# QKV products as one fp32 matmul instead of three rounded ones, in an eight-core LSTM and local-attention kernel

## The chip, the cores and the metric

The kernel runs on all eight cores of one Trainium2 chip, two dies of four cores. Every core runs the same program on its own stretch of the sequence, and nothing is exchanged between cores. The time is the device time of the slowest core in microseconds (us). Each core has five engines: PE (TensorE, matmuls), DVE (VectorE), ACT (ScalarE), POOL (GpSimd) and SP (SyncE, which here only starts DMA transfers). They run side by side and wait for each other by semaphores.

## The reference, cut to what matters

An LSTM runs over the sequence, then six layers of local attention and feed-forward with shifted tokens:

```python
def attn_layer(x, Wqkv, qs, ksc, Wo):
    qkv = x @ Wqkv                                  # (n, 256) @ (256, 3072)
    q, k, v = jnp.split(qkv, 3, -1)
    ...                                             # l2norm, scales, rotary tables
    out = local_attention(q, k, v)                  # 16 heads of 64, windows of 64
    return out.transpose(0, 2, 1, 3).reshape(b, n, INNER) @ Wo
for i in range(DEPTH):                              # DEPTH = 6
    x = attn_layer(shift_tokens(x), Wqkv[i], q_scale[i], k_scale[i], Wo[i]) + x
    x = ffn_layer(shift_tokens(x), ln_g[i], ln_b[i], W1[i], b1[i], W2[i], b2[i]) + x
return x_in + x
```

All of it is float32. The change is about `x @ Wqkv` alone.

## The kernel before, in words

The program has two stages in one block, so that an engine goes from the first to the second without a barrier.

**The LSTM stage** cuts the sequence into 32 segments that run side by side, 72 steps (`STEPS`) one after the other. A step is a chain PE, ACT, DVE, ACT, DVE: products with `wh` (line 334), three tanh, cell and state, and a transpose of the new state (`hT`, line 477), which starts the next step. Beside it PE multiplies the inputs with `wx` (line 346). SP issues the transfers of later weights after given steps (`prefetch`).

**The layer stage** works on tiles of 128 tokens. A core does 24 tiles in six layers, fewer in later layers. Of 22 tiles the attention and feed-forward are computed ("asks"); of the other two, the first tiles of layers 1 and 3, only K and V are needed by their neighbour. The `Wqkv` of a layer is cut into six pieces of 512 columns (`PIECES`): 0 and 2 are Q, 1 and 3 are K, 4 and 5 are V. A whole tile needs all six, the other kind (called `k` in the code) four. Each piece is two products of a 128x128 block of `x` with a 128x512 block of weights (k = 1 and 0, the two halves of the 256 input columns), so there are 140 pieces and 280 products.

Work goes by slots (`passes`). In a slot every engine runs a fixed list, written out by hand, for four tiles at once: `y`, whose Q, K and V are made; `x`, the asking tile before it, whose attention and first feed-forward half are done; `p`, the one before that, whose last product `w2_rows` (line 1054) is done; and, in two slots, `k`, a K-and-V tile ahead of `y`. On PE the QKV products (`qkv`, line 897) stand between the steps of the attention of `x`.

**The QKV product before the change.** A product is three matmuls of the type float32r with 128x512 results that add up in one PSUM bank: `x_high` with `wq_high`, `x_high` with `wq_low`, and `x_low` with `wq_high`. Both operands are therefore split in two. For `x`, ACT writes the rounded `x_high` (line 191), then POOL subtracts to get `x_low` (line 194), once a tile. For the weights, SP loads each piece of 128x1024 into one of four places of `wq_stage`; ACT writes `wq_high` (line 1562), DVE subtracts to get `wq_low` (line 1569), and then the place is free again. The six pieces of layer 0 are split in quarters during LSTM steps 16 to 43. The 30 pieces of layers 1 to 5 are split in the slots about the change of layer, after the last tile of the old layer has used the piece (`split_w`, `renewed`): three pieces as "early" and three as "late" ones where the next tile asks, all six early where the next tile is a `k` tile. PE waits for the semaphores of `x_low` and, in the first tiles of a layer, of `wq_low`.

Of the kernel before, what the change touches and what calls it, by code (L numbers as in the profile page):

```python
# [6 lines left out]
F32R = mybir.dt.float32r  # L7
# [22 lines left out]
STAGES = 4  # L30
# [43 lines left out]

SPLITS, QUARTERS = 16, 4
# [97 lines left out]
class Shared:  # L173


    def __init__(self, nc, sb, sem, xa, edge, consts_in, CONSTS):
        self.nc, self.xa, self.edge, self.consts_in, self.CONSTS = nc, xa, edge, consts_in, CONSTS
        self.xb = sb("xb", [P, KT * (SPAN + 2)])
        self.x_high, self.x_low = (sb(name, [P, 3, KT, TILE], F32R) for name in ("x_high", "x_low"))
# [5 lines left out]
        self.high_done, self.low_done = Count(sem("high_done"), lambda tile: (1,)), Count(sem("low_done"), lambda tile: (1,))  # L185
# [23 lines left out]
def lstm_stage(nc, block, sb0, sem0, steps_in, Wx, Wh, small_in_dram, shared, prefetch, pieces_of_w):  # L209
# [5 lines left out]
    with ExitStack() as ctx:  # L215
# [40 lines left out]
        blanked, ended, again_edged, again_high, again_low = sem("blanked"), sem("ended"), sem("again_edged"), sem("again_high"), sem("again_low")  # L256
# [27 lines left out]
        def _(pool):  # L284
# [25 lines left out]
            shared.high_done.wait(pool, TILES[0], 1)  # L310
            shared.low_done.inc(shared.low_part(TILES[0]))
            pool.wait_ge(flag_set, 1)
            apart_ = pool.value_load(flag[0:1, 0:1], min_val=0, max_val=1)
            with pool.If(apart_ > 0):
                shared.low_done.wait(pool, TILES[0], 1)
# [7 lines left out]
                pool.wait_ge(again_high, 1)  # L323
                shared.low_part(TILES[0]).then_inc(again_low, 1)
                pool.wait_ge(again_low, 1)

        @block.tensor
        def _(pe):
# [53 lines left out]
            with where_apart(nc, pe, apart_, past):  # L382
# [10 lines left out]
                pe.wait_ge(again_low, 1)  # L393

        @block.scalar
        def _(act):
# [26 lines left out]
            shared.high_done.inc(shared.high_part(TILES[0]))  # L423
            act.wait_ge(flag_set, 1)
            apart_ = act.value_load(flag[0:1, 0:1], min_val=0, max_val=1)
            with act.If(apart_ > 0):
# [7 lines left out]
                shared.high_part(TILES[0]).then_inc(again_high, 1)  # L434
                act.wait_ge(again_high, 1)

        @block.vector
        def _(dve):
# [64 lines left out]
            for t in range(STEPS):  # L503
# [7 lines left out]
                if t - SPLITS - QUARTERS in range(PIECES * QUARTERS):  # L511
                    pieces_of_w.split_low(dve, *divmod(t - SPLITS - QUARTERS, QUARTERS))
# [50 lines left out]
def layer_stage(nc, block, sb0, sem0, shared, consts, weights, dram, out):  # L563
# [3 lines left out]
    with ExitStack() as ctx:  # L567
# [3 lines left out]
        def sem(name):  # L571
# [3 lines left out]
        xa, xb, edge, zeros, x_high, x_low, kT, power, u = (shared.xa, shared.xb, shared.edge, shared.zeros, shared.x_high, shared.x_low,  # L575
                                                            shared.kT, shared.power, shared.u)
        high_done, low_done = shared.high_done, shared.low_done
        pieces_of_w, wo_, w1_, w2_, wo_in, w1_in, w2_in = weights
        Wo, W1, W2 = dram
        wq_high, wq_low = pieces_of_w.high, pieces_of_w.low  # L580
# [143 lines left out]
        def renewed(tile, late):  # L724


            if tile is None or not tile.last or tile.final:
                return []
            early = range(3) if TILES[tile.i + 1].asks else range(PIECES)
            return [c for c in range(PIECES) if (c not in early) == late]  # L730

# [3 lines left out]

        def ahead_of(l):

            return l * PIECES + STAGES
# [25 lines left out]
        def _(pool):  # L764
            def split_x(tile):

                high_done.wait(pool, tile, 1)
                low_done.inc(shared.low_part(tile))

# [61 lines left out]
            def slot(p, x, y, k):  # L831
# [24 lines left out]
                for tile in behind(y):  # L856
                    split_x(tile)
# [4 lines left out]
        def _(pe):  # L862
# [20 lines left out]
            def qkv(y, c, k):  # L883

                if k == 1:
                    if c == y.pieces[0]:
                        low_done.wait(pe, y, 1)
                    if y.first or y.first_asks:
                        pe.wait_ge(pieces_of_w.low_done, y.l * PIECES + c + 1)
# [6 lines left out]
                for n, (x_part, w_part) in enumerate(((x_high, wq_high), (x_high, wq_low), (x_low, wq_high))):  # L896
                    ins = nc.tensor.matmul(mm[bank(y, c)][:, :], x_part[:, place, k, :], w_part[:, c, k, :], start=(k == 1 and n == 0), stop=(k == 0 and n == 2))  # L897
# [227 lines left out]
        def _(act):  # L1125
# [6 lines left out]
            def split_x(tile):  # L1132
# [4 lines left out]
                low_done.wait(act, tile, 1, back=3)  # L1137
                high_done.inc(shared.high_part(tile))

            def split_w(tile, places, late=False):  # L1140

                for c in renewed(tile, late)[places]:
                    pe_mm.wait(act, tile, c + 1)
                    pieces_of_w.split_high(act, (tile.l + 1) * PIECES + c)
# [99 lines left out]
            def slot(p, x, y, k):  # L1244
# [3 lines left out]
                split_w(x, slice(0, 1), late=True)  # L1248
# [496 lines left out]
```

## Time and profile before

| | us |
|---|---|
| median of 3 runs (960.24 to 964.82) | 962.32 |
| the profiled execution's own time | 963.0 |
| its span on the slowest core, core 5 | 961.2 |
| spans of the eight cores | 956.2 to 961.2 |
| PE busy (share of the span) | 842.8 (88%) |
| DVE busy | 639.5 (67%) |
| ACT busy | 653.6 (68%) |
| POOL busy | 464.1 (48%) |
| a 512 KB load of `wq_stage`, from issue to landing (page, part 6) | 4.0 |

The granted TensorE clock was 0.988 to 0.995 of 2.4 GHz on all cores. A matmul's recorded duration holds its way through the array, in which the next one already runs; how long PE needs for one in a row of them is read from start to start. An fp32 matmul stands in the trace as two records of matmul and weight load each, a float32r matmul as one. An fp32 transpose is one record too.

### The profile page before, as it was taken

The numbers are of one execution on the slowest core, as the hardware profiler recorded it, in microseconds if no ns is written. First come the engines' busy times: TensorE is split into PE (matmuls) and PEld (weight loads), VectorE is DVE, ScalarE is ACT, GpSimd is POOL, SyncE is SP. The second block draws the span as 40 slices with busy tenths as digits, with TensorE's granted clock in tenths as the row PEclk, the third lists the DMA queues.
The fourth block names the chain that finished last, engine by engine and source line by source line (L and its number), as shares of the span: only waits on it lengthen the run. The fifth ranks groups of instructions, "written<-read, shape, count | busy, mean of one in ns | idle before, by whom it ended". The sixth has DMA issues, their size and how long they took to land.

```text
span 961.2 us, 27919 instructions; the slowest of 8 cores (956.2 to 961.2 us)
## 1 busy us (share of the span) xinstructions
PE 842.8 (88%) x11207; PEld 680.0 (71%) x11207; DVE 639.5 (67%) x1611; ACT 653.6 (68%) x1813; POOL 464.1 (48%) x592
## 2 busy tenths in 40 slices
PE   6677777778899999999998999989999999999987
PEld 3455555555778777878877888768787778777866
DVE  3556665555666778676678666796778677867761
ACT  1334433332797788779787977887788778877882
POOL 1000011114555768765575556676656665666530
PEclk8999999999899999999999999999999999999999
DMA  5230111200000004220013300032102410121000
GB/s 142 91 98 25 56 60 47 80 19 3 1 2 1 2 1 133 61 78 3 1 40 120 112 2 1 10 124 106 34 2 89 146 36 2 45 103 37 6 8 6
DMA packets 11430, 46.45 MB, mean 48 GB/s; under 512 B 1440, under 2 KB 2720, under 8 KB 10016
## 3 DMA queue, kind: packets, MB, share of 16 engines
q1 hardware_dynamic: 11152, 44.43, 14.5%
q8 instruction: 91, 1.49, 0.6%
q14 instruction: 43, 0.35, 0.1%
q10 hardware_dynamic: 144, 0.18, 0.1%
HBM read 44.21 MB, written 0.39 MB: 46 GB/s over the span
## 4 chain that ended last, share of the span: by engine, by line
PE 43%; ACT 33%; DVE 13%; issue 7%; POOL 2%; DMA 2%; DVEq 0%; SPq 0%; POOLq 0%; ACTq 0%
ACT pr L1196 15%; PE st L1008 8%; PE mm L897 5%; PE ports L334 5%; PE st L984 4%; PE st L975 4%; PE tt L910 3%; ACT pT L1130 3%; ACT raw L1130 3%; ACT L1196 2%; PE dd L960 2%; PE vv L1008 2%; ACT state L404 2%; ACT sq L1156 2%; ACT tcell L412 2%
## 5 line engine op out<-in xcount | busy, mean ns | idle before, releaser
L794 POOL TENSOR_TENSOR turned<-raw,rotl 128x256 f32<-128x256 f32 x176 | 134.5, 784 | 153.6 <-issue 98.5
L897 PE MATMUL mm<-wq_high,x_high 128*128 128x512 f32 x280 | 125.9, 450 | 7.3 <-issue 3.3
L1196 ACT ACTIVATE pr<-st,nb,qn 128x128 f32<-128x128 f32 x264 | 118.2, 497 | 0.4
L897 PE MATMUL mm<-wq_low,x_high 128*128 128x512 f32 x280 | 111.9, 400 | 0.0
L897 PE MATMUL mm<-wq_high,x_low 128*128 128x512 f32 x280 | 111.7, 399 | 0.0
L303 POOL TENSOR_SCALAR xa<-hT 128x20 f32<-128x20 f32 x64 | 16.7, 291 | 196.1 <-DVE hT L477 196.1
L334 PE MATMUL ports<-wh,hT 128*32 128x128 f32 x1136 | 48.5, 280 | 57.1 <-DVE hT L477 52.6
L404 ACT ACTIVATE state<-ports 128x128 f32<-128x128 f32 x72 | 20.0, 278 | 114.2 <-PE ports L334 102.8
L334 PEld LDWEIGHTS ports<-wh,hT 128*32 128x32 f32 x1136 | 30.1, 109 | 89.7 <-issue 88.0
L805 POOL TENSOR_TENSOR qn<-ss,power 128x8 f32<-128x8 f32 x44 | 87.0, 1976 | 3.7
L346 PE MATMUL of_x<-wx,xs 128*32 128x256 f32 x1152 | 81.2, 390 | 4.9 <-DVE wx L487 4.3
L1335 DVE TENSOR_TENSOR qk<-raw,rotl 128x512 f32<-128x512 f32 x92 | 75.0, 816 | 14.9 <-ACT raw L1130 14.3
L805 POOL TENSOR_TENSOR kn<-ss,power 128x8 f32<-128x8 f32 x48 | 82.2, 1713 | 4.0
L1008 PE MATMUL st<-xnT,w 128*128 128x128 f32 (+1 forms) x616 | 77.9, 278 | 2.0 <-ACT xnT L1130 0.9
L1008 PEld LDWEIGHTS st<-xnT,w 128*128 128x128 f32 x616 | 72.3, 192 | 7.3 <-ACT xnT L1130 5.1
L1130 ACT ACTIVATE qT<-tt 128x512 f32<-128x512 f32 x44 | 26.3, 598 | 73.6 <-PE tt L910 72.1
L943 PE MATMUL pt<-ident,pr 128*128 128x128 f32 x352 | 56.4, 283 | 13.7 <-ACT pT L1130 10.7
L897 PEld LDWEIGHTS mm<-wq_high,x_high 128*128 128x128 f32 x280 | 53.7, 192 | 18.3 <-issue 6.8
L1156 ACT ACTIVATE sq<-mm 128x512 f32<-128x512 f32 x92 | 58.8, 639 | 10.0 <-PE mm L897 10.0
L1054 PE MATMUL pt<-u,w 128*128 128x128 f32 (+1 forms) x528 | 63.6, 275 | 2.2 <-DVE u L1440 2.2
L943 PEld LDWEIGHTS pt<-ident,pr 128*128 128x128 f32 x352 | 38.3, 141 | 37.3 <-DVE pr L1401 32.4
L1354 DVE TENSOR_TENSOR qk<-qk,turned 128x512 f32<-128x512 f32 x92 | 64.1, 697 | 0.4
(148 smaller groups left out, 2311.0 us busy)
## 6 DMA issues: line engine op xcount, KB each, us to landing
wq_stage<-in_Wqkv SPq DMA_DIRECT2D x36, 512.0 KB, 4.0
w<-in_W SPq DMA_DIRECT2D x5, 1408.0 KB, 6.6
wo<-in_Wo SPq DMA_DIRECT2D x5, 1024.0 KB, 5.7
w<-in_W SPq DMA_DIRECT2D x5, 768.0 KB, 4.2
w<-in_W SPq DMA_DIRECT2D x2, 704.0 KB, 4.2
wx<-in_Wx SPq DMA_DIRECT2D x2, 512.0 KB, 7.5
wh<-in_Wh SPq DMA_DIRECT2D x2, 512.0 KB, 12.0
wo<-in_Wo SPq DMA_DIRECT2D x2, 512.0 KB, 4.4
```

Of the source, the lines that this page charges most:

```text
L334: ins = nc.tensor.matmul(bank[j * QUAD:(j + 1) * QUAD, 0:cols.stop - cols.start], left(k), w[:, k, j, cols], start=False, stop=(k == KT - ...
L346: ins = nc.tensor.matmul(of_x[n % 2][q * QUAD:(q + 1) * QUAD, 0:4 * HC], xs[:, k, j % SEG, j // SEG:j // SEG + SEGS], wx[:, k, q, :], star ...
L794: ins = nc.gpsimd.tensor_tensor(dst[:, :, a, :], src[:, :, 1 - a, :], tab[:, :, a, :].broadcast_to([P, 8, HALF]), ALU.mult)
L805: norm_in.inc(nc.gpsimd.tensor_tensor(qn[:, y.b, hs] if c % 2 == 0 else kn[:, hs], ss[:, y.r, c, :], power[:, 0:8], ALU.pow))
L897: ins = nc.tensor.matmul(mm[bank(y, c)][:, :], x_part[:, place, k, :], w_part[:, c, k, :], start=(k == 1 and n == 0), stop=(k == 0 and n = ...
L943: last_ins = nc.tensor.transpose(columns(pt, n), pr[:, q % 2, n * TILE:(n + 1) * TILE], ident[:, :])
L1008: last_ins = nc.tensor.matmul(columns(bank, at)[:, lo:], w1[:, k, tile * P:(tile + 1) * P], xnT[:, k, lo:], start=(starts and k == 0), sto ...
L1130: return nc.scalar.activation(dst, src, ACT.Identity, **kw)
L1156: nc.scalar.activation(sq[:, bank(y, c), :], mm[bank(y, c)][:, :], ACT.Square)
L1196: ins = nc.scalar.activation(pr[:, q % 2, n * TILE:(n + 1) * TILE], columns(st_of[q], n), ACT.Exp, bias=nb[:, at:at + 1], scale=qn[:, x.b, ...
L1335: mul_done.inc(nc.vector.tensor_tensor(heads(qk[:, c, :]), heads(raw[:, c, :]), tab.broadcast_to([P, 8, DHEAD]), ALU.mult))
L1354: ins = nc.vector.tensor_tensor(qk[:, c, :], qk[:, c, :], turned[:, bank(y, c), :], ALU.add)
```

## The change

Each product is one fp32 matmul of `x_own` with `wq`. There is no split of `x` or of weights: ACT copies the tile into `x_own` where it wrote `x_high`, POOL's subtraction is gone, and `split_w` is gone from ACT and DVE. The memory of `wq_high`, `wq_low` and `wq_stage` holds two whole copies of the QKV weights, `wq[:, l % 2]`, used by even and odd layers in turn. SP loads the pieces of layer 0 after LSTM steps 2 to 12, those of layer 1 at its entry to the layer stage, without a wait, and those of layer l + 2 during the last tile of layer l, each after the last product that reads the old piece. The constants and `wo`, `w1`, `w2` of layer 0 are loaded at other LSTM steps.

```diff
@@ Shared
-    def high_part(self, tile):
-        return self.nc.scalar.activation(self.x_high[:, tile.i % 3, :, :], self.shifted(tile.c), ACT.Identity)
-
-    def low_part(self, tile):
-        return self.nc.gpsimd.tensor_tensor(self.x_low[:, tile.i % 3, :, :], self.shifted(tile.c), self.x_high[:, tile.i % 3, :, :], ALU.subtract)
+    def take_own(self, tile):
+        return self.nc.scalar.activation(self.x_own[:, tile.i % 3, :, :], self.shifted(tile.c), ACT.Identity)
...
@@ lstm_stage, scalar and vector
-                if t - SPLITS in range(PIECES * QUARTERS):
-                    pieces_of_w.split_high(act, *divmod(t - SPLITS, QUARTERS))
...
-                if t - SPLITS - QUARTERS in range(PIECES * QUARTERS):
-                    pieces_of_w.split_low(dve, *divmod(t - SPLITS - QUARTERS, QUARTERS))
...
@@ layer_stage, sync
-                if y is not None and y.last and not y.final:
-                    for n in range(ahead_of(y.l + 1), min(ahead_of(y.l + 2), DEPTH * PIECES)):
-                        pieces_of_w.load(sp, n)
+                if y is TILES[0]:
+                    for c in range(PIECES):
+                        pieces_of_w.load(sp, 1, c)
+                if y is not None and y.last and y.l + 2 < DEPTH:
+                    for c in range(PIECES):
+                        pe_mm.wait(sp, y, c + 1)
+                        pieces_of_w.load(sp, y.l + 2, c)
...
@@ layer_stage, tensor, qkv
-                        low_done.wait(pe, y, 1)
+                        own_in.wait(pe, y, 1)
                     if y.first or y.first_asks:
-                        pe.wait_ge(pieces_of_w.low_done, y.l * PIECES + c + 1)
+                        pieces_of_w.wait(pe, y.l, c)
...
-                for n, (x_part, w_part) in enumerate(((x_high, wq_high), (x_high, wq_low), (x_low, wq_high))):
-                    ins = nc.tensor.matmul(mm[bank(y, c)][:, :], x_part[:, place, k, :], w_part[:, c, k, :], start=(k == 1 and n == 0), stop=(k == 0 and n == 2))
+                ins = nc.tensor.matmul(mm[bank(y, c)][:, :], x_own[:, place, k, :], wq[:, y.l % 2, c, k * PIECE:(k + 1) * PIECE], start=(k == 1), stop=(k == 0))
...
@@ layer_stage, scalar (vector in the same manner, five calls)
-                split_w(x, slice(0, 1), late=True)
...
-                split_w(x, slice(1, None), late=True)
...
-                split_w(y, slice(0, 2))
...
-                split_w(y, slice(2, None))
...
@@ prefetch
-            for n in range(STAGES):
-                after_step(2 + 2 * n)
-                pieces_of_w.load(sp, n)
+            for c in range(PIECES):
+                after_step(2 + 2 * c)
+                pieces_of_w.load(sp, 0, c)
...
-                after_step(45 + 8 * n)
+                after_step(24 + 8 * n)
```

The order of the instructions changes as follows. On PE, in a slot of layer 5 where the last two of four QKV products, the transposes of the attention weights (`pt`), the scores (`st`), and the first attention values (`dd`) follow each other, before:

```order
L897 MATMUL mm<-wq_high,x_high 128x512
L897 MATMUL mm<-wq_low,x_high 128x512
L897 MATMUL mm<-wq_high,x_low 128x512
L943 MATMUL pt<-ident,pr 128x128 x4
L927 MATMUL st<-kT,qT 64x128 x16
L943 MATMUL pt<-ident,pr 128x128 x4
L897 MATMUL mm<-wq_high,x_high 128x512
L897 MATMUL mm<-wq_low,x_high 128x512
L897 MATMUL mm<-wq_high,x_low 128x512
L960 MATMUL dd<-pT,va 64x64 x2
```

and after, from the `w2_rows` ahead of the four products on:

```order
L1021 MATMUL pt<-u,w 128x128 x12
L864 MATMUL mm<-wq,x_own 128x512 x4
L910 MATMUL pt<-ident,pr 128x128 x4
L894 MATMUL st<-kT,qT 64x128 x16
L910 MATMUL pt<-ident,pr 128x128 x4
L864 MATMUL mm<-wq,x_own 128x512
L927 MATMUL dd<-pT,va 64x64 x2
```

Nothing has moved there; each group of three rows has become one. On ACT, in the second half of the first slot of layer 5, before:

```order
L1156 ACTIVATE sq<-mm 128x512 [waits sum_done,qk_in,pe_mm]
L1130 ACTIVATE raw<-mm 128x512
L1562 ACTIVATE wq_high<-wq_stage 128x1024 [waits wq_in2,pe_mm]
L1562 ACTIVATE wq_high<-wq_stage 128x1024 [waits wq_in3,pe_mm]
L1130 ACTIVATE oT<-dd 128x512 [waits pe_dd]
L1130 ACTIVATE qT<-tt 128x512 [waits pe_tt]
```

and after:

```order
L1097 ACTIVATE pT<-pt 128x512 [waits pe_pt]
L1116 ACTIVATE sq<-mm 128x512 [waits sum_done,qk_in,pe_mm]
L1097 ACTIVATE raw<-mm 128x512
L1097 ACTIVATE oT<-dd 128x512 [waits pe_dd]
L1097 ACTIVATE qT<-tt 128x512 [waits pe_tt]
```

The two late splits ahead of `oT` are gone; the rest of ACT's list keeps its order. On SP, at the end of the LSTM stage and the entry to the layer stage (the row L740 or L711 is that entry), before:

```order
L1548 DMA wq_stage<-in_Wqkv 128x1024 [waits wq_low_done,first_h_ready] x6
L1618 DMA wo<-in_Wo 128x1024 [waits first_h_ready]
L1620 DMA wo<-in_Wo 128x1024 [waits first_h_ready]
L1618 DMA w<-in_W 128x1408 [waits first_h_ready]
L1620 DMA w<-in_W 128x1408 [waits first_h_ready]
L1618 DMA w<-in_W 128x768 [waits first_h_ready]
L1620 DMA w<-in_W 128x768 [waits first_h_ready]
L740 UNCONDITIONAL_BRANCH
L1548 DMA wq_stage<-in_Wqkv 128x1024 [waits wq_low_done] x6
```

and after:

```order
L1534 DMA w<-in_W 128x768 [waits first_h_ready]
L1536 DMA w<-in_W 128x768 [waits first_h_ready]
L711 UNCONDITIONAL_BRANCH
L1488 DMA wq<-in_Wqkv 128x1024 x6
L1488 DMA wq<-in_Wqkv 128x1024 [waits pe_mm] x6
```

Six loads now follow the last `w2` transfer with no wait of their own, while the LSTM still runs.

## Rows read from the trace of the kernel before

**Rows 1.** The page, part 4: the chain that ended last, by engine.
```profile
PE 43%; ACT 33%; DVE 13%; issue 7%; POOL 2%; DMA 2%; DVEq 0%; SPq 0%; POOLq 0%; ACTq 0%
```

**Rows 2.** Busy time by stretch: window, length, PE, PEld, DVE, ACT, POOL, PEclk, DMA share, GB/s.
```profile
241.00:249.00 8.00, 7.13 (x32) 5.89 (x33) 3.87 (x8) 5.81 (x22) 2.77 (x5) 0.57 0.00 0
300.00:600.00 300.00, 283.18 (x2773) 238.48 (x2772) 214.40 (x439) 244.19 (x631) 190.86 (x221) 1.00 0.14 44
```

**Rows 3.** Groups of PE instructions by shape: count, busy us, mean ns, idle before.
```profile
L897 PE MATMUL mm<-wq_high,x_low 128*128 128x512 f32 x280 | 111.7, 399 | 0.0
L1054 PE MATMUL pt<-u,w 128*128 128x128 f32 x480 | 58.0, 276 | 2.2 <-DVE u L1440 2.2
```

**Rows 4.** Timeline of an LSTM step and a steady slot: start us, duration us, instruction, count.
```profile
62.32 1.07 PE L346 MATMUL of_x<-wx,xs 128*32 128x256 f32 x16
...
669.65 2.84 PE L1054 MATMUL pt<-u,w 128*128 128x128 f32 x24
669.85 0.60 ACT L1130 ACTIVATE kT<-tt 128x512 f32<-128x512 f32 x1 [0.21 <-PE tt L910]
...
675.14 0.60 PE L943 MATMUL pt<-ident,pr 128*128 128x128 f32 x4
675.78 0.60 ACT L1130 ACTIVATE pT<-pt 128x512 f32<-128x512 f32 x1
```

**Rows 5.** Timeline, the same slot later.
```profile
678.48 0.34 PE L960 MATMUL dd<-pT,va 128*64 128x64 f32 x4 [0.42 <-ACT pT L1130]
...
682.97 0.63 PE L943 MATMUL pt<-ident,pr 128*128 128x128 f32 x4 [0.54 <-ACT pT L1130]
```

**Rows 6.** Chain of waits, the end of a steady slot: start us, us, what ran.
```profile
721.36 1.41 PE mm L897 x6
...
723.24 0.61 ACT kT L1130
```

**Rows 7.** One line of the code, L1003, and its places in three slots (timeline).
```profile
L1003 PE MATMUL pt<-ident,xn x44: 272/286/303, 265.1 to 948.2; 128*128 128x128 f32 x44
...
692.18 0.41 PE L1003 MATMUL pt<-ident,xn 128*128 128x128 f32 x2
...
723.31 0.41 PE L1003 MATMUL pt<-ident,xn 128*128 128x128 f32 x2
...
757.25 0.41 PE L1003 MATMUL pt<-ident,xn 128*128 128x128 f32 x2
```

**Rows 8.** Chain of waits in the first slot of layer 4.
```profile
749.29 1.89 ACT wq_high L1562 x2
```

**Rows 9.** Timeline of PE in the slots with a `k` tile, layers 1 and 3.
```profile
367.58 1.95 PE L1054 MATMUL pt<-u,w 128*128 128x128 f32 x16
...
382.11 0.66 PE L943 MATMUL pt<-ident,pr 128*128 128x128 f32 x4
...
628.40 1.95 PE L1054 MATMUL pt<-u,w 128*128 128x128 f32 x16
631.11 0.50 PE L897 MATMUL mm<-wq_high,x_high 128*128 128x512 f32 x1 [0.76 <-POOL x_low L194]
...
635.60 0.47 PE L897 MATMUL mm<-wq_high,x_high 128*128 128x512 f32 x1 [1.44 <-DVE wq_low L1569]
...
643.70 0.66 PE L943 MATMUL pt<-ident,pr 128*128 128x128 f32 x4
```

**Rows 10.** Chain of waits in the first two slots of the layer stage.
```profile
223.54 4.57 PE mm L897 x12
...
244.88 4.35 PE mm L897 x12
```

**Rows 11.** Timeline of LSTM steps, the transpose that ends each.
```profile
61.05 0.24 DVE L477 STREAM_TRANSPOSE hT<-h 128x64 f32<-128x64 f32 x1
...
63.76 0.24 DVE L477 STREAM_TRANSPOSE hT<-h 128x64 f32<-128x64 f32 x1
...
66.47 0.24 DVE L477 STREAM_TRANSPOSE hT<-h 128x64 f32<-128x64 f32 x1
```

More of the change, by code:

```diff
@@ L178, in __init__ @@
         self.xb = sb("xb", [P, KT * (SPAN + 2)])
-        self.x_high, self.x_low = (sb(name, [P, 3, KT, TILE], F32R) for name in ("x_high", "x_low"))
+        self.x_own = sb("x_own", [P, 3, KT, TILE])
         self.kT = sb("kT", [P, 2, HEADS // 2, 3 * WINDOW])
@@ L314, in _ @@
             with pool.If(apart_ > 0):
[L315 removed]
+                shared.own_in.wait(pool, TILES[0], 1)
                 with pool.Fori(0, SEGS - 1):
@@ L722, in layer_stage @@
         U_ORDER = [2, 3, 4, 5, 0, 1]
[L724 to L730, printed above, removed]
         def bank(y, c):
             return y.pieces.index(c) % 2
-        def ahead_of(l):
-            return l * PIECES + STAGES
         @block.sync
@@ L1130, in copy, with take_own @@
                 return nc.scalar.activation(dst, src, ACT.Identity, **kw)
-            def split_x(tile):
+            def take_own(tile):
                 if tile.l:
@@ L1136, in split_x @@
                 pe_mm.wait(act, tile, PIECES, back=3)
[L1137 to L1144, printed above, removed]
+                own_in.inc(shared.take_own(tile))
             @present
@@ L1289, in slot @@
                 for tile in behind(y):
-                    split_x(tile)
+                    take_own(tile)
                 gelu(x, 0)
@@ L1320, in at_edge @@
                 done.inc(nc.vector.tensor_scalar(before_edge(buf, 1), before_edge(buf, 1), edge[:, 1:2], None, ALU.mult))
-            def split_w(tile, places, late=False):
-                for c in renewed(tile, late)[places]:
-                    pieces_of_w.split_low(dve, (tile.l + 1) * PIECES + c)
             @present
@@ L1536, in __init__, with load, wait @@
     def __init__(self, nc, sb, sem, Wqkv):
-        self.nc, self.dram = nc, Wqkv
-        self.high, self.low = (sb(name, [P, PIECES, KT, PIECE], F32R) for name in ("wq_high", "wq_low"))
-        self.stage = sb("wq_stage", [P, STAGES, KT * PIECE])
-        self.landed = [sem(f"wq_in{n}") for n in range(STAGES)]
-        self.high_done, self.low_done = sem("wq_high_done"), sem("wq_low_done")
-    def load(self, eng, n):
-        if n >= STAGES:
-            eng.wait_ge(self.low_done, n - STAGES + 1)
-        l, c = divmod(n, PIECES)
-        eng.dma_start(self.stage[:, n % STAGES, :], self.dram[l, :, c * KT * PIECE:(c + 1) * KT * PIECE]).then_inc(self.landed[n % STAGES], 16)
-    def flat(self, part, n):
-        return part[:, n % PIECES, :, :].rearrange("p k n -> p (k n)")
-    def part(self, of, n, quarter):
-        if quarter is None:
-            return of
-        width = KT * PIECE // QUARTERS
-        return of[:, quarter * width:(quarter + 1) * width]
-    def split_high(self, eng, n, quarter=None):
-        if not quarter:
-            eng.wait_ge(self.landed[n % STAGES], (n // STAGES + 1) * 16)
-        ins = self.nc.scalar.activation(self.part(self.flat(self.high, n), n, quarter), self.part(self.stage[:, n % STAGES, :], n, quarter), ACT.Identity)
-        if quarter in (None, QUARTERS - 1):
-            ins.then_inc(self.high_done, 1)
-    def split_low(self, eng, n, quarter=None):
-        if not quarter:
-            eng.wait_ge(self.high_done, n + 1)
-        ins = self.nc.vector.tensor_tensor(self.part(self.flat(self.low, n), n, quarter), self.part(self.stage[:, n % STAGES, :], n, quarter),
-                                           self.part(self.flat(self.high, n), n, quarter), ALU.subtract)
-        if quarter in (None, QUARTERS - 1):
-            ins.then_inc(self.low_done, 1)
+        self.dram = Wqkv
+        self.wq = sb("wq", [P, 2, PIECES, KT * PIECE])
+        self.landed = [[sem(f"wq{half}_in{c}") for c in range(PIECES)] for half in range(2)]
+    def load(self, eng, l, c):
+        eng.dma_start(self.wq[:, l % 2, c, :], self.dram[l, :, c * KT * PIECE:(c + 1) * KT * PIECE]).then_inc(self.landed[l % 2][c], 16)
+    def wait(self, eng, l, c):
+        eng.wait_ge(self.landed[l % 2][c], (l // 2 + 1) * 16)
 def build_program(nc, steps_in, Wx, Wh, small, Wqkv, qk_scales, Wo, W1, W2, layer_vecs, rotary, window_masks, edges, own_x,
```

46 lines of the change are left out of this document (12 added, 34 removed).

## The prediction

> **What bounds the kernel now.** I read the page first, its chain by engine above all. PE holds 43% of the chain that ended last and ACT 33% [rows 1], so neither alone sets the time, and the question is where in a slot each of them does. The table of busy time by stretch then says that PE is busy for 283 of 300 us in the layer stage, at the full granted clock of 2.4 GHz [rows 2]. A busy share of 94% is no proof of a bound, since a record contains the way through the array. So I went on by start times.
>
> One line that runs once a slot, the turning back of the normalised tile (L1003), serves as a clock for slots: 44 records, two a slot, from 265.1 to 948.2 us. A steady slot takes 723.31 - 692.18 = 31.13 us; one at a change of layer takes 757.25 - 723.31 = 33.94 us [rows 7]. The 22 places have 21 stretches between them: 15 steady, three changes of layer without a `k` tile, two with one, and the last.
>
> Inside a steady slot the timeline shows two phases. From the `kT` copy on ACT at 669.85 to the `pT` copy at 675.78, ACT and PE run side by side and end together: PE starts `w2_rows` at 669.65, then four QKV products, and at 675.14 four transposes, whose result is what `pT` copies [rows 4]. These four products are on a path that has no slack worth naming. After that ACT leads: PE waits 0.42 us for ACT ahead of the attention values and 0.54 us ahead of the last transposes, each time right behind QKV products [rows 5]. From 682.97 us to the next slot PE leads again; the chain runs through two products of 1.41 us and then ACT's `kT` [rows 6].
>
> **What a product costs.** 24 records of `w2_rows` take 2.84 us, the last one 0.276 of it, so they start (2.84 - 0.276) / 23 = 0.1115 us apart [rows 3, 4]. From 669.65 to 675.14 us there are 24 of them and 12 float32r matmuls: 5.49 - 24 x 0.1115 = 2.81, or 0.234 us for one, 0.70 for a product of three [rows 4].
>
> An fp32 matmul of 512 columns does not occur before. The fp32 records that do occur tell how it grows. One of 128 columns takes 0.1115 us; two passes of 128 columns at 2.4 GHz are 0.107, which leaves 0.005. One of 256 columns, on a quarter of the array so that four run at once: 16 records take 1.07 us, less the tail of 0.276 - 0.1115 = 0.165, in four rounds of 0.226 [rows 3, 4]; two passes are 0.213. So a record is two passes over its columns, and an fp32 matmul is two records, since the 12 `w2_rows` matmuls of the program are 24 records. For 512 columns that gives 0.427 us from the passes alone, 0.452 from twice the 256-column round. I take 0.432, the passes and the 0.005 of the 128-column row, because full-array records are the nearer kind: 0.864 a product against 0.70, **0.16 us more**, between 0.15 and 0.20. All 280 products together make PE 46 us longer [rows 3]; most of this text is about how much of that shows.
>
> The rows give 0.234 us for one float32r pass of 512 columns. The Trainium skill (TensorE: Matmul & The Clock Gate, "Back-to-back issue gap") puts a pass at N / 2.4 + 2.5 ns, here 0.216. By that page the three passes would be 0.65 and the four 0.86, the difference 0.22, and the whole sum below, an estimate, would come to about +19 us in place of +12.5. The measured row decides here, and I keep 0.16.
>
> **Part by part.**
>
> *Four products ahead of `pT`* (each slot): no stall stands behind them, so 4 x 0.164 = +0.66 us [rows 4].
>
> *Four products in ACT's phase*: one of them is followed by the 0.42 us wait, which swallows its 0.16. The other three lie ahead of the 0.54 us wait, 0.49 in all [rows 5]. I take 0, at most 0.1.
>
> *Four products at the end*: the two ahead of `kT` are on the chain, +0.33 [rows 6]. The one before them stands beside DVE's sum of the attention, and the last beside ACT's mask copies; those paths are within about 0.1 us of PE's, so I take 0.04 and 0.08.
>
> A steady slot thus grows by s = 1.1 us, and 15 of them by **+16.5**.
>
> *Splits of the weights.* A slot at a change of layer is 33.94 - 31.13 = 2.8 us longer; its chain runs through `wq_high` on ACT, 1.89 us of it in one place ahead of `oT` [rows 7, 8]. Without splits nothing distinguishes it from a steady slot; the weights came a whole layer earlier. So 1.1 - 2.8 = -1.7, three times: **-5.1**. What is late next is PE, which is in the 1.1 already.
>
> *The slots with a `k` tile.* From `w2_rows` to the transposes there pass 382.11 - 367.58 = 14.53 us and 643.70 - 628.40 = 15.30, with waits of 0.76 for `x_low` and 1.44 for `wq_low` among them [rows 9]. Afterwards the same stretch holds 24 fp32 records (2.68), 12 products (10.37) and four transposes (0.45): 13.5. That is -1.0 and -1.8, and the end of the slot gives +0.45 each: **-1.9**.
>
> *The first two slots.* Nothing there hides PE. Before, 12 matmuls took 4.57 and 4.35 us, 0.37 each against 0.234 elsewhere [rows 10], and the granted clock of the second stretch averages 0.57, so mostly at the 1.2 GHz level [rows 2]. Each group of four products costs +0.66 at full clock and twice that at half: 0.7 to 1.3. I take 0.7 and 1.0, and 7 further products of the first slot at 0.164: **+2.9**. The last slot has one product, **+0.1**.
>
> *`x` alone.* POOL's `x_low` was waited for only in the `k` slots [rows 9], counted above. ACT's copy stays.
>
> *The LSTM.* The quarter splits start with step 16. The step from 61.05 to 63.76 ends before the first of them can matter, the next one, to 66.47, contains it, and both take 2.71 us [rows 11]; the splits run in idle time. **0**. The new loads are bounded from both sides. Six transfers of 512 KB are issued without a wait near LSTM step 44; at 4.0 us each one after the other that is 24 us, nine steps. If PE's instructions come late then by 0.3 us a step, it is +3; and at best the calmer queue of steps 18 to 43 gives 1 back. I keep -1 and +3 for the range. Loads of later layers have a layer's time to land, and SP's new waits on PE's pieces end before the wait for `wo` behind them would.
>
> Sum: 16.5 - 5.1 - 1.9 + 2.9 + 0.1 = **+12.5 us**. The profiled execution took 963.0 (span 961.2), 0.7 above the median of the runs shown; 962.3 + 12.5 gives **975 us**.
>
> **Rivals.**
>
> *Relief wins (faster).* If ACT rather than PE sets the phase that ends at 675.78, the four products there cost nothing and s falls to 0.25 or so. In favour: ACT runs without a pause up to `pT`. Against: PE's transposes end as `pT` starts, after 5.49 us without a gap. The sum then is 15 x 0.25 + 3 x (0.25 - 2.8) - 2.8 + 0.7 = -6, **956 us**. The place decides from s of about 0.5 on, below which the five changes of layer outweigh the rest. Chance 0.05.
>
> *All hidden but the clock of slots (no change).* s between 0.45 and 0.65, as if two of the four products were covered: 959 to 967 us. Chance 0.06.
>
> *The fp32 record is longer than its passes.* Bound it by 1.07 / 4 x 2 = 0.535, the 256-column rounds with nothing taken off for the tail. A product is then 1.07, 0.37 more; the waits of 0.42 and 0.54 no longer swallow their share, s is about 3, and the sum near +50: **1013 us**. Against: the 128-column row, which fits two passes within 5%. Chance 0.05.
>
> *The transfers collide with the LSTM.* +3 on top of the sum, **978 us**; inside the forecast's own range.
>
> *The change doesn't do what it says:* the product might not become two records of two passes. With one record of 0.43 the kernel would gain at once, but no fp32 matmul here shows it. It shares the chance of the first rival.
>
> **How the numbers follow.** My forecast and the transfers hold 0.84, and their own range is 970 to 985: s from 0.9 (a product at 0.15 and 0.1 of slack more) to 1.4 (0.20), times 18 slots, and the transfers. I widen it to 967 to 989 for half-clock stretches and an fp32 record between 0.45 and 0.48. No change from which a measurement can tell this kernel is 0.5%, 957.5 to 967.1 us. Faster 0.05; same 0.07; slower 0.88.
>
> **What would show it.** In the profile after: records of the QKV line 0.43 us apart (0.45 or more: the step on the product is wrong); steady slots of 32.2 us by the same clock line, and three changes of layer of the same length; the four products ahead of the transposes taking 3.45 us with no idle time behind them, and `pT` starting 0.66 later; the waits of 0.42 and 0.54 shrunk to about 0.25 and 0.05; LSTM steps of 2.71, also about step 44. The forecast is wrong if steady slots stay at 31.1, or if they grow by over 1.4.

## The result, and the profile after the change

| | before | after |
|---|---|---|
| median, us | 962.08 (4 runs, 960.24 to 964.82) | 975.58 (4 runs, 975.07 to 975.96) |
| ratio of the times | | 1.0138, 95% interval 1.0113 to 1.0163 |
| span of the slowest core in the profiled execution | 961.2 | 973.3 (core 4) |

The kernel became 13.5 us slower; 975 was forecast, in a range of 967 to 989. The total alone says little, though: of its terms the two largest held, and two smaller ones, the LSTM and the first two slots, missed by about 2.5 us each in opposite directions. Here and below a ratio leaves out executions in which the cores of one die ran some per cent longer at a lower granted clock, while a median is taken over all of them.

The page after the change, parts 1, 4 and 5 (busy us, share, instructions; the chain by engine; two groups with count, busy us, mean ns, idle before):

```profile
PE 870.9 (89%) x10927; PEld 625.8 (64%) x10927; DVE 596.6 (61%) x1557; ACT 619.7 (64%) x1759; POOL 431.2 (44%) x568
...
PE 72%; ACT 12%; DVE 9%; issue 5%; DMA 1%; DVEq 0%; SPq 0%; POOLq 0%; POOL 0%; ACTq 0%
...
L864 PE MATMUL mm<-wq,x_own 128*128 128x512 f32 x560 | 270.4, 601 | 3.8 <-issue 3.8
...
L970 PE MATMUL pt<-ident,xn 128*128 128x128 f32 x44 | 8.4, 273 | 0.5 <-DVE xn L1381 0.5
```

ACT, DVE and POOL lost 34, 43 and 33 us of work; PE gained 28 us of recorded busy time. The chain that ended last moved from 43% PE and 33% ACT [rows 1] to 72% PE and 12% ACT. Relief went to engines with time to spare, and the load to the one that holds the end. The 280 products are 560 records now. A mean of 601 ns against 399 [rows 3] doesn't mean that a record takes PE half as long again: records of 601 ns start 0.430 us apart, as the next lines show, so they overlap. Start times tell. The timeline of the steady slot that answers to [rows 4, 5], core 4 (start us, duration us, instruction, count, idle before and what ended it):

```profile
713.92 3.60 PE L864 MATMUL mm<-wq,x_own 128*128 128x512 f32 x8
...
717.36 0.60 PE L910 MATMUL pt<-ident,pr 128*128 128x128 f32 x4
...
717.99 0.60 ACT L1097 ACTIVATE pT<-pt 128x512 f32<-128x512 f32 x1 [0.53 <-PE pt L910]
...
720.69 0.34 PE L927 MATMUL dd<-pT,va 128*64 128x64 f32 x4 [0.26 <-ACT pT L1097]
...
725.19 0.63 PE L910 MATMUL pt<-ident,pr 128*128 128x128 f32 x4
```

Eight records stand between 713.92 and 717.36: 3.44 us, or 0.430 for one and 0.86 for a product. ACT, which ran on without a pause up to `pT` before, now sits idle for 0.53 us until PE's transposes. From `pT` to the last transposes pass 725.19 - 717.99 = 7.20 us, against 682.97 - 675.78 = 7.19 before [rows 4, 5]: the four products in ACT's phase are hidden to a hundredth. The wait of 0.42 us shrank to 0.26, and that of 0.54 is no longer marked in the timeline.

The end of the same slot, from the chain of waits (start us, us, what ran):

```profile
730.68 0.86 PE mm L864 x2
...
732.20 1.72 PE mm L864 x4
...
734.39 0.61 ACT kT L1097
```

The two products ahead of `kT` are 1.72 us where they were 1.41 [rows 6].

The line that serves as the clock of slots (L970 now) in layers 4 and 5, from the timeline of core 4:

```profile
702.02 0.38 PE L970 MATMUL pt<-ident,xn 128*128 128x128 f32 x2
...
734.19 0.38 PE L970 MATMUL pt<-ident,xn 128*128 128x128 f32 x2
...
766.29 0.38 PE L970 MATMUL pt<-ident,xn 128*128 128x128 f32 x2
...
798.64 0.38 PE L970 MATMUL pt<-ident,xn 128*128 128x128 f32 x2
```

A steady slot is 32.17 us where it was 31.13; the slot at the change of layer is 766.29 - 734.19 = 32.10 where it was 33.94 [rows 7].

The whole program can be cut at such marks. On the slowest core of each execution, worked out from the starts of this line, of the first product and of the LSTM's `hT` transposes (differences taken before rounding):

| part | before, us | after, us | difference | predicted |
|---|---|---|---|---|
| up to the first `hT` | 16.8 | 16.2 | -0.6 | 0 |
| 71 LSTM steps | 199.7 | 202.2 | +2.6 | 0 |
| last `hT` to the first product | 7.0 | 7.2 | +0.1 | 0 |
| to the first mark (first two slots) | 41.5 | 41.9 | +0.4 | +2.9 |
| 15 steady slots | 467.4 | 483.2 | +15.7 | +16.5 |
| 3 changes of layer | 101.8 | 96.3 | -5.5 | -5.1 |
| 2 slots with a `k` tile | 81.7 | 80.4 | -1.4 | -1.9 |
| last slot | 32.0 | 32.4 | +0.4 | +0.1 |
| from the last mark | 13.1 | 13.5 | +0.4 | 0 |
| span | 961.2 | 973.3 | +12.1 | +12.5 |

**The miss in the LSTM.** The 49th step takes 3.8 to 5.2 us on all eight cores after the change (4.50 on average) and 2.71 before. Timeline of core 0:

```profile
141.95 4.88 SPq L1488 DMA_DIRECT2D wq<-in_Wqkv  x6
...
152.15 0.24 DVE L463 STREAM_TRANSPOSE hT<-h 128x64 f32<-128x64 f32 x1
...
154.60 0.41 PE L334 MATMUL of_x<-wx,xs 128*32 128x256 f32 x2 [2.83 <-issue]
...
157.31 0.25 DVE L463 STREAM_TRANSPOSE hT<-h 128x64 f32<-128x64 f32 x1
```

SP issues all six loads of layer 1 within 5 us. Some ten us after the first of them PE stands still for 2.83 us for "issue", that is, for nothing that the profile shows, ahead of two products of the inputs. The recurrent products are queued behind them, and the step ends at 157.31 instead of about 154.9.

**The miss in the first two slots.** Their length depends on how much of them a core spends at the 1.2 GHz level. Windows from the first product to the first mark (length, then PE, PEld, DVE, ACT, POOL busy, granted clock, DMA share, GB/s); before, cores 5 and 4:

```profile
223.50:265.00 41.50, 37.62 (x225) 28.39 (x225) 27.62 (x55) 23.85 (x66) 22.43 (x27) 0.88 0.01 2
...
221.50:260.00 38.50, 33.90 (x226) 25.02 (x227) 28.22 (x55) 23.75 (x66) 22.88 (x27) 1.00 0.01 2
```

after, cores 4 and 2:

```profile
225.60:267.50 41.90, 38.54 (x202) 21.56 (x203) 27.93 (x55) 23.72 (x65) 22.65 (x26) 0.96 0.01 1
...
224.00:264.20 40.20, 35.21 (x196) 20.12 (x197) 26.77 (x53) 23.41 (x65) 21.15 (x23) 1.00 0.01 2
```

At a full clock throughout, the stretch is 38.4 us before and 40.2 after. Three cores before and four after spend 3.3 to 3.4 us at 1.2 GHz, and take 39.9 and 41.9. So like against like the change costs +1.8 to +2.0 (the mean over all cores is 40.1 against 41.8). The core that was slowest before had 10.2 us at 1.2 GHz, and the one after 3.4, which hid most of it.

### The profile page after: what moved, and what is told of

Its sections match the earlier page's. It is cut to its first block, busy times and chain, and to the rows that moved or that the text cites. A ratio compares the mean times of both kernels' runs of the same rounds, so it can differ in the third digit from the quotient of the medians.

```text
span 973.3 us, 27189 instructions; the slowest of 8 cores (967.7 to 973.3 us)
## 1 busy us (share of the span) xinstructions
PE 870.9 (89%) x10927; PEld 625.8 (64%) x10927; DVE 596.6 (61%) x1557; ACT 619.7 (64%) x1759; POOL 431.2 (44%) x568
## 4 chain that ended last, share of the span: by engine, by line
PE 72%; ACT 12%; DVE 9%; issue 5%; DMA 1%; DVEq 0%; SPq 0%; POOLq 0%; POOL 0%; ACTq 0%
PE mm L864 23%; PE st L975 8%; PE pt L1021 6%; PE ports L322 5%; PE tt L877 5%; PE dd L927 5%; PE st L942 5%; PE st L951 4%; PE pt L910 3%; ACT raw L1097 2%; PE st L894 2%; PE dd L975 2%; PE vv L975 2%; ACT state L392 2%; ACT tcell L400 2%
## 5 line engine op out<-in xcount | busy, mean ns | idle before, releaser
L864 PE MATMUL mm<-wq,x_own 128*128 128x512 f32 x560 | 270.4, 601 | 3.8 <-issue 3.8
L864 PEld LDWEIGHTS mm<-wq,x_own 128*128 128x128 f32 x560 | 95.0, 192 | 68.5 <-issue 66.4
L910 PEld LDWEIGHTS pt<-ident,pr 128*128 128x128 f32 x352 | 40.1, 141 | 48.1 <-DVE pr L1352 32.3
L877 PE MATMUL tt<-ident,qk 128*128 128x128 f32 x368 | 57.1, 278 | 12.5 <-ACT kT L1097 12.5
L1097 ACT ACTIVATE pT<-pt 128x512 f32<-128x512 f32 x88 | 56.1, 637 | 12.8 <-PE pt L910 12.6
L877 PEld LDWEIGHTS tt<-ident,qk 128*128 128x128 f32 x368 | 41.8, 141 | 34.8 <-issue 18.5
```

What stands on the lines that cost most here:

```text
L864: ins = nc.tensor.matmul(mm[bank(y, c)][:, :], x_own[:, place, k, :], wq[:, y.l % 2, c, k * PIECE:(k + 1) * PIECE], start=(k == 1), stop=( ...
L877: last_ins = nc.tensor.transpose(columns(tt, j), qk[:, c, j * P:(j + 1) * P], ident[:, :])
L910: last_ins = nc.tensor.transpose(columns(pt, n), pr[:, q % 2, n * TILE:(n + 1) * TILE], ident[:, :])
L1097: return nc.scalar.activation(dst, src, ACT.Identity, **kw)
```

## The experiments

Each ratio is to the kernel before, run on the same chip beside it (medians 961.5 and 961.9 us in the two sets). The kernel after was not run again in these sets; its 975.58 stands beside a before of 962.08. "Sum of slots" is the time between the first and last marks on the slowest core: 683.0 before, 692.2 after. It is sharper than the total, since it holds neither the LSTM nor the first slots; but its last slot comes out 1.5 us shorter on cores on which no stretch at 1.2 GHz falls into it. Seven of eight cores had such a stretch after the change; in experiments 2 and 4 no core had one.

**1 and 2. The two halves of the change apart.** No splits, but three float32r matmuls. All products use one piece of weights, rounded once, so this kernel leaves out the other weights and its result is not the reference's:

```diff
-                ins = nc.tensor.matmul(mm[bank(y, c)][:, :], x_own[:, place, k, :], wq[:, y.l % 2, c, k * PIECE:(k + 1) * PIECE], start=(k == 1), stop=(k == 0))
+                for n in range(3):
+                    ins = nc.tensor.matmul(mm[bank(y, c)][:, :], x_own[:, place, k, :], pieces_of_w.rounded[:, k, :], start=(k == 1 and n == 0), stop=(k == 0 and n == 2))
```

> The kernel after with three float32r matmuls a product again, but without splits: the tile and one piece of weights, the same for all products, are written once in rounded form, so the result is not the reference's. It separates the two halves of the change. If they add up as the prediction's sum has it (each product 0.16 us shorter than in fp32, splits gone): steady slots 31.1 us, the three changes of layer 31.1 too in place of 33.9, the two slots with a k tile 1.5 to 2.5 us shorter than before, and the LSTM stage about 2 us longer from the six loads without a wait. Sum -8.4 - 4 + 2 = -10, so 952 us, ratio 0.989. Rival: the splits ran in time that something else takes anyway, then 959 to 963.

Measured: 952.26 us (951.35 to 954.63), ratio 0.9898, 0.9882 to 0.9913, as expected.

The kernel before with all its splits, but one fp32 matmul:

```diff
-                for n, (x_part, w_part) in enumerate(((x_high, wq_high), (x_high, wq_low), (x_low, wq_high))):
-                    ins = nc.tensor.matmul(mm[bank(y, c)][:, :], x_part[:, place, k, :], w_part[:, c, k, :], start=(k == 1 and n == 0), stop=(k == 0 and n == 2))
+                ins = nc.tensor.matmul(mm[bank(y, c)][:, :], x_high[:, place, k, :].bitcast(F32), wq_high[:, c, k, :].bitcast(F32), start=(k == 1), stop=(k == 0))
```

> The kernel before with one fp32 matmul a product, of x_high and wq_high, and all splits still done (the low parts are computed and not used, so the result differs from the reference's by the rounding). If the halves add up: steady slots 32.1 to 32.2 us, as after; the three changes of layer about 34.5 (they are led by ACT and DVE in part, so they take 0.5 to 1.1 more); the k slots 1.5 to 2 longer than before. Sum 15.5 + 2.5 + 3 + 1.5 = +22, so 984 us, ratio 1.023. Rival: the changes of layer and the k slots hide the longer products wholly, then +17 and 979.

Measured: 981.23 us, ratio 1.0200, 1.0184 to 1.0216, between the expectation (984) and its rival (979).

| | float32r, splits (before) | float32r, no splits | fp32, splits | fp32, no splits (after) |
|---|---|---|---|---|
| sum of slots | 683.0 | 669.3 | 699.8 | 692.2 |
| steady slot (mean of 15) | 31.2 | 31.2 | 32.2 | 32.2 |
| change of layer | 33.9 | 31.05 | 34.3 | 32.1 |
| last slot | 32.0 | 31.9 | 30.8 | 32.4 |
| slot with `k` tile | 40.5, 41.3 | 38.4, 38.5 | 41.5, 41.5 | 40.2, 40.2 |

The steady slots depend on the kind of product alone: 1.05 us each, with splits or without. Dropping the splits brings its time back in the five slots at a change of layer (three without and two with a `k` tile) and nowhere else: 13.5 us with float32r products, 9.1 with fp32. The sums of slots differ by 13.7 and by only 7.6, the latter because the fp32 kernel with splits has the short last slot. The difference between 13.5 and 9.1 has a reason in the table. With splits, a slot at a change of layer grows by only 0.3 us when the products get longer; its chain of waits still runs through ACT's `wq_high`, as before [rows 8]. Once the splits are gone PE bounds this slot too, and the same products cost 1.05. The slots with a `k` tile grow by 1.0 and 0.2 with splits, by 1.7 each without. Relief on ACT is thus worth less to a kernel with more PE work. The page of the second kernel shows the mixture, 64% of the chain PE and 18% ACT, and below it stands the piece of the chain in its first slot of layer 4:

```profile
PE 64%; ACT 18%; DVE 10%; issue 6%; DMA 2%; DVEq 0%; SPq 0%; POOLq 0%; POOL 0%; ACTq 0%
...
762.92 1.89 ACT wq_high L1561 x2
```

**3. The loads of layer 1 spread over LSTM steps.** The kernel after, with the six loads after steps 46, 50, ... 66 in place of all at once:

```diff
-                if y is TILES[0]:
-                    for c in range(PIECES):
-                        pieces_of_w.load(sp, 1, c)
...
+            for c in range(PIECES):
+                after_step(46 + 4 * c)
+                pieces_of_w.load(sp, 1, c)
```

> The kernel after with the six loads of layer 1 issued after LSTM steps 46, 50, ..., 66 in place of all at once near step 44. Theory: the six transfers together hold up PE's instructions, which makes LSTM step 49 take 3.8 to 5.2 us on every core. Then step 49 is 2.71 to 2.9 again and the time 973.5 us, ratio 1.012. Rival: PE's instructions come late there for another reason, such as their own place in memory; then step 49 stays above 3.5 and the time 975.5.

Measured: 972.67 us (972.27 to 973.15), ratio 1.0114, 1.0099 to 1.0129. That is 2.9 us below the kernel after by the medians and 2.3 by the ratios, whose intervals overlap; the two were run in different sets. The traces tell more. Step 49 took 2.71 to 2.97 us on all cores; the LSTM 198.9 on average against 200.7 after and 199.0 before. The sum of slots stayed at 691.9. The same moment on core 0, its timeline and a window:

```profile
151.56 0.41 PE L334 MATMUL of_x<-wx,xs 128*32 128x256 f32 x2 [0.64 <-issue]
...
143.00:157.00 14.00, 10.57 (x320) 7.40 (x320) 7.77 (x37) 4.63 (x20) 2.46 (x10) 1.00 0.14 46
```

and the window in the kernel after, core 0:

```profile
143.00:157.00 14.00, 9.42 (x269) 6.17 (x260) 6.47 (x30) 4.04 (x18) 1.97 (x8) 1.00 0.81 256
```

The place of the "issue" wait is the same; with the DMA engines 14% busy it lasts 0.64 us and hides ahead of the step's own wait, with 81% it lasts 2.83. The ten kernels of this study fall in two groups by it. The five that issue these loads at once (after and experiments 1, 4, 5 and 6) show a mean step 49 of 4.5 to 5.0 us, the other five 2.71 to 2.81. That the wait ends with a fetch of PE's own instructions is my reading of "issue". No record names it, but the DMA packets in the traces bear it out: on all eight cores after the change PE resumes 2.3 to 2.6 us behind the start of a 16 KB packet of the queue q8, kind "instruction" (on core 0 at 152.27, PE at 154.60), and on the three cores that still wait 0.64 us with the loads spaced 2.2 to 2.3 us behind one (on core 0 at 149.25, PE at 151.56). What moves is the packet: it starts 7.0 to 8.6 us behind the one before it with the loads at once, 5.8 to 5.9 with them spaced. That q8 serves PE is not shown.

**4 and 8. One product moved behind the transposes.** If the four products ahead of `pT` are what costs, moving the last of them behind the first transposes should give time back. Applied to the kernel after, and, as a control, to the kernel before:

```diff
                 qkv(y, 1, 1)
-                qkv(y, 1, 0)
                 set_bits(y)
                 turn_qk(k, 1)
                 keep_busy(draining(x, y), 8)
                 turn_p(x, 0)
+                qkv(y, 1, 0)
```

> The kernel after with the fourth of the four products ahead of the transposes for pT (qkv(y, 1, 0)) moved behind the first transposes and ahead of the scores. Theory: the four products are on the path to pT, ACT waits 0.5 us there, and 0.86 us of PE's work moved behind it ends this wait; ACT's own list then leads and each slot is 0.5 to 0.66 us shorter, 21 slots, so 963 to 965 us, ratio 1.002. Rival 1: the scores, 0.86 us later against the transposes, make the row maxima on DVE late, ACT's exponentials wait for them, and only 0.2 to 0.3 a slot is left: 970. Rival 2: PE's sum of work is the bound wherever a product stands: 975.5.

Measured: 970.39 us, ratio 1.0084, 1.0069 to 1.0099.

> The kernel before with the same product (three float32r matmuls, 0.70 us) behind the first transposes. The prediction holds that PE and ACT reached pT together, so PE's lead is nothing ACT can use: ACT's exponentials end at 675.4 and its list runs without a pause. Expected 0 to -0.05 us a slot, 961 to 962 us, ratio 0.999 to 1.000. If PE had been the only bound there, 0.28 a slot as in the fp32 kernel would come back: 956. If the later scores delay the row maxima, +0.1 to +0.3 a slot: 964 to 968.

Measured: 970.85 us, ratio 1.0081, 1.0064 to 1.0098.

Timeline of the moved version of the kernel after, core 2:

```profile
715.20 0.60 PE L910 MATMUL pt<-ident,pr 128*128 128x128 f32 x4
715.56 0.62 ACT L1116 ACTIVATE sq<-mm 128x512 f32<-128x512 f32 x1
...
716.03 0.63 ACT L1097 ACTIVATE pT<-pt 128x512 f32<-128x512 f32 x1
...
717.63 0.66 PE L910 MATMUL pt<-ident,pr 128*128 128x128 f32 x4
...
718.32 0.60 ACT L1097 ACTIVATE pT<-pt 128x512 f32<-128x512 f32 x1 [0.20 <-PE pt L910]
```

The first `pT` does come 0.66 us earlier within the slot and waits for nothing. But between `w2_rows` and the second transposes PE has the same work as ever, and it is the second `pT` that waits for PE now, 0.20 us. A steady slot shrinks by 0.3 us, not by the 0.66 that were expected: the wait passed on to the next transposes. The time is what one rival of the expectation gave, by another way than it gave; its late row maxima did not happen here. Nor is all of the time the move's: the sum of slots is 6.5 us less than after the change, and 1.5 of it is the last slot, which has no stretch at 1.2 GHz on any core here. Whether the move keeps the clock up there is open.

In the kernel before the move cost time: 970.85 where 961 to 962 was expected, above the 964 to 968 of the rival with late row maxima too. Timeline of its moved version, core 3, with the mark of the slot first:

```profile
664.63 0.41 PE L1003 MATMUL pt<-ident,xn 128*128 128x128 f32 x2
...
678.39 0.66 PE L943 MATMUL pt<-ident,pr 128*128 128x128 f32 x4
...
679.03 0.62 ACT L1156 ACTIVATE sq<-mm 128x512 f32<-128x512 f32 x1
679.51 0.62 ACT L1130 ACTIVATE pT<-pt 128x512 f32<-128x512 f32 x1
```

and the mark of the slot of [rows 4] before:

```profile
660.87 0.41 PE L1003 MATMUL pt<-ident,xn 128*128 128x128 f32 x2
```

PE's transposes come 0.5 us earlier within the slot than before, yet `pT` starts at the same place of it (14.88 us behind the mark, 14.91 before), right behind `sq`. So at this place ACT's phase ends only 0.03 us ahead of PE's: before the change the two were tied. What is late are the scores, by 0.25 us, and with them the exps (17.61 us behind the mark against 17.31), and the slot grows by 0.38. That is this rival's way. Over the 15 steady slots and the three changes of layer it is 6.8 us, most of what the sum of slots grew by (690.1 against 683.1 on average over the cores).

**5 and 6. A small product added, ahead of `pT` and in ACT's phase.** The kernel after, with one more fp32 matmul of 128 columns a tile, ahead of the first product of piece 1 or of piece 2 ((c, k) == (2, 1)):

```diff
+                if (c, k) == (1, 1):
+                    nc.tensor.matmul(mm[bank(y, c)][:, 0:TILE], x_own[:, place, k, :], wq[:, y.l % 2, c, k * PIECE:k * PIECE + TILE], start=(k == 1), stop=(k == 1), skip_group_check=True)
```

> The kernel after with one more fp32 matmul of 128 columns (two records of 0.11 us) ahead of the first product of piece 1, that is among the four products on the way to pT; the product behind it writes over its result. If that place has no slack, as the prediction's term for it says, each slot is 0.22 us longer: 24 tiles, +5.3, so 980.9 us where after took 975.6, ratio 1.019. If ACT led there instead, 975.6 to 977.

Measured: 982.79 us (982.48 to 985.46), ratio 1.0219, 1.0200 to 1.0237.

> The same added matmul ahead of the first product of piece 2, in ACT's phase, where PE waits 0.42 us from start to start behind it for the copy pT. If that wait swallows it, the steady slots stay at 32.1 and the time at 975.6 us, ratio 1.014. Rival: PE's sum of work bounds the slot wherever a product stands; then +4.9 and 980.5, as for the added matmul ahead of pT.

Measured: ratio 1.0169, 1.0145 to 1.0194, or 978.1 us against 961.9. The median over all of its six runs, 1007.5 us, is not comparable.

The marks of one steady slot, core 5 of the first probe:

```profile
705.37 0.38 PE L972 MATMUL pt<-ident,xn 128*128 128x128 f32 x2
...
737.75 0.38 PE L972 MATMUL pt<-ident,xn 128*128 128x128 f32 x2
```

and of the same slot, core 5 of the second:

```profile
697.76 0.38 PE L972 MATMUL pt<-ident,xn 128*128 128x128 f32 x2
...
729.92 0.38 PE L972 MATMUL pt<-ident,xn 128*128 128x128 f32 x2
```

That is 32.38 and 32.16 us, where it was 32.17 after the change. Ahead of `pT` every steady slot grows by 0.22 us where the clock is at 1.00, the full length of two records of 0.11: no slack there. In ACT's phase no steady slot is a tenth longer: hidden. That is what the two probes were for. But the total is 2 us above the expectation in the first and halfway between two theories in the second, and the steady slots do not explain it. Part of the answer is in windows of the first probe, in the slot behind the first change of layer, core 0:

```profile
421.00:424.00 3.00, 3.00 (x42) 2.05 (x41) 0.92 (x2) 1.68 (x5) 0.35 (x1) 0.81 0.34 137
```

and core 5:

```profile
421.00:424.00 3.00, 3.00 (x43) 1.91 (x41) 1.64 (x4) 2.25 (x6) 0.94 (x2) 1.00 0.46 186
```

The granted clock of core 0 is 0.81 there, a level that neither the kernel before nor the one after shows in any of its cores. In this execution cores 0 to 3 show it in five to eight stretches of 3.5 to 5.9 us, nearly all at or behind a change of layer, and cores 4 to 7 in none. The sum of slots is 699.0 to 701.1 on the first four and 695.3 to 695.6 on the others, which is 4.6 to 4.9 us more than after the change at an equal last slot, close to what the product should cost. The second probe has one or two such stretches on cores 0 to 3, each with a `k` slot 0.8 to 1.0 us longer, and 43.4 us in the first two slots of its slowest core against 41.9. The Trainium skill (TensorE: Matmul & The Clock Gate, "Seeing it yourself") tells of such a third level, 13/16 of 2.4 GHz, for a whole die whose cores run dense matmuls together. The level agrees with the windows here, and in the first probe so does the die. In the moved version of the kernel before only cores 0 and 1 show it. That it holds as long as the load lasts does not agree: all eight cores run this load, and PE is 94% busy before [rows 2] and 97% after at a clock of 1.00, core 4:

```profile
300.00:600.00 300.00, 290.30 (x2582) 211.68 (x2581) 198.90 (x420) 228.96 (x609) 175.03 (x207) 1.00 0.13 44
```

What starts the 0.81 was not settled.

**7. Both mends together**: the move of experiment 4 and the loads of experiment 3.

> Both edits that gained: the fourth product behind the first transposes (970.4 alone) and the loads of layer 1 spaced (972.7 alone, after 975.6). They act in different stages and should add up: 975.6 - 5.2 - 2.9 = 967.5 us, ratio 1.006, still slower than before. Rival: part of the 5.2 was the last slots' half-clock stretch that happened to fall well; then 969 to 970.

Measured: 970.06 us, ratio 1.0077, 1.0057 to 1.0098. The LSTM gain is there (198.5 on average against 201.4 with the move alone), and the sum of slots is 685.5 to 686.0 on six cores, as with the move alone. On cores 2 and 3 it is 689.3 and 690.7: they show the 0.81 level in seven stretches, which cost about 3.5 us on each. So in the execution that was profiled the clock of these two cores took back what the LSTM had gained. Whether that is why the median did not move either stays open: by the ratios experiments 4 and 7 differ by 0.7 us, within their intervals, where 2.9 was expected. The expectation's rival gave this time (969 to 970), but not this way, since the last slot is the short one on seven of eight cores here as in experiment 4. None of the variants that do the whole work came below the kernel before.

## Why the prediction was right or wrong

*The bound and the price of a product: held.* A record takes 0.430 us, two passes of 512 columns at 2.4 GHz being 0.427; a product 0.86 as predicted. Four of them ahead of `pT` took 3.44 (3.45 was said), and all later marks of the slot moved. The steady slots grew by 1.05 us each, 15.7 in all against 16.5. In the slot shown, 0.63 of this stand ahead of `pT` (0.66), nothing in ACT's phase (0), and 0.42 at the end of the slot and the start of the next (0.45). Experiment 5 shows that the place has no slack, experiment 6 that the other one has; experiment 2 that the steady slots owe nothing to the splits.

The Trainium skill (TensorE: Matmul & The Clock Gate, "Back-to-back issue gap") puts a matmul of 512 columns, by its formula for the isolated gap, at 0.216 us. For an fp32 record taken as two such passes that comes true: twice 0.216 is 0.432, measured 0.430. It was the float32r matmul, at 0.234 by the row, that it priced too low, and hence the +19 that it would give.

*Why "relief wins" failed, and how near it was.* Its condition was that ACT sets the phase ending at `pT`. Experiment 8 shows ACT and PE tied there within 0.03 us before the change, so the idle-free run of ACT that spoke for the rival was real. But a tie gives no cover: whatever is added on one of two tied paths is paid in full.

*Changes of layer and `k` slots: the mechanism held.* -5.5 for -5.1, and -1.4 for -1.9. In the `k` slots the stretch from `w2_rows` to the transposes took 13.70 us, not 13.5, which is 0.2 twice. What is late next is PE, as said; the table of experiments 1 and 2 shows it by the 0.3 and 1.05 us that the longer products cost with splits and without.

*The first two slots: mis-sized.* +2.9 was forecast, with groups of four products at 0.7 to 1.3. At equal clock it is +1.8 to +2.0, and on the slowest cores +0.4. Two things were wrong: a price at the half-clock level was added from one core's window [rows 2, 10], though cores differ from 0 to 10 us in how long they spend there; and the further seven products were taken as unhidden, which the shortfall at full clock (1.8 against the 0.66 + 0.66 + 1.15 that they would give) does not bear out. Start times at full clock, core 4 before and core 2 after, show where: the last of the first tile's twelve products starts 1.68 us later than before, and the eleven of the next tile that lie ahead of the mark bring this only to 1.90.

*The LSTM: wrong.* The sum had 0. The expected collision of the transfers was written down as a rival with +3, and it is what happened: +2.6 on the slowest core, +1.7 on average over the cores, of which step 49 alone is 1.8, and 2.3 to 2.9 us of the time by experiment 3. The forecast kept it in its range but gave the term itself nothing. Its shape was not 0.3 us in each of nine steps but one wait of 2.83 us in one step. The 0 for the quarter splits in idle time did hold: with the loads spaced, the LSTM without splits takes 198.9 on average, with them 199.0.

*The cancelling.* The LSTM missed by +2.6 and the first two slots by -2.5; so the spans differ by 12.1 where 12.5 was forecast. Between the first mark and the last the terms agree by themselves (+9.3 for +9.6); ahead of it the total agrees by luck.

## What to carry to other kernels

Before work moves from one engine to another, cut the program at one mark a slot and ask in each kind of slot whose work ends last: here relief counted in five slots of 22, the price in nearly all. Where two engines are tied, an addition to either is paid in full, and moving work past the place can hand the wait to the next one, or, as in the kernel before, cost time. Loads that lose their waits come in a burst, so put them between steps by hand where a chain bound by latency runs beside them.

## What the runs showed of the hardware

- An fp32 matmul of 512 columns is two records that start 0.430 us apart, so 0.86 in all; a float32r one 0.234. Three float32r passes, 0.70, are 19% cheaper than one fp32 product.
- Behind six loads of 512 KB issued within 5 us, with the DMA engines 81% busy, PE stood still for 2.83 us ahead of an instruction for which the profile shows no wait; with 14% it was 0.64. A 16 KB packet of an "instruction" queue starts 2.2 to 2.6 us ahead of the end of each of these waits.
- In the first two slots after the LSTM PE spends 0 to 10.2 us at 1.2 GHz, different from core to core in one execution. In the kernel before, this goes with 38.4 to 41.5 us for the first two slots.
- A granted clock of 0.81 came and went within 3.1 to 6.3 us, on cores 0 to 3 only, in four of the ten kernels. Behind the first mark such a stretch went with a slot longer by 0 to 1.05 us, and by nothing in the moved version of the kernel before.
